# The second Hadamard transform of a feed-forward as three elementwise levels and a 128x128 f32 product, in five stages

### What does this kernel compute?

```python
def _layernorm(x, axis=-1, eps=1e-05):
    m = jnp.mean(x, axis=axis, keepdims=True)
    v = jnp.var(x, axis=axis, keepdims=True)
    return (x - m) / jnp.sqrt(v + eps)
...
def act_quant(x):
    scale = 127.0 / jnp.clip(jnp.max(jnp.abs(x), axis=-1, keepdims=True), EPS)
    q = jnp.clip(jnp.round(x * scale), -128.0, 127.0) / scale
    return x + jax.lax.stop_gradient(q - x)
...
def h_bitlinear(x, w):
    xq = act_quant(fwht(x))      # fwht: Walsh-Hadamard transform over the last axis, times 1/sqrt(n)
    wq = weight_quant(w)         # -1, 0 or 1 times the mean of |w|
    return jnp.einsum('bsh,oh->bso', xq, wq)
gate = h_bitlinear(hidden_states, w_gate)          # 256 -> 1024
up = h_bitlinear(hidden_states, w_up)              # 256 -> 1024
return h_bitlinear(jax.nn.silu(gate) * up, w_down) # 1024 -> 256, its fwht is the "second Hadamard"
...
x = x + _L0_ffn_ref(_layernorm(x, axis=-1), ...)
```

### What was edited?

The feed-forward's pipeline has five stages (a to e) in place of four.

- Second Hadamard: VectorE multiplies silu by up in two halves, one of them in place in PSUM, and does level 1 into `h1`. GpSimd does levels 2 and 3 on 128x512 tiles (`h2`, `h3`), eight operations for each pair. TensorE does the other seven with a 128x128 f32 matrix: 8 products for each block of 128 tokens, 16 for each pair, each with 128 columns and its own output. The high and low parts, the 512x512 matrix, its load and its cast are gone.
- First Hadamard: the raw x is turned; the mean is taken off one column afterwards (`centre`), and the inverse deviation multiplies the scales. ScalarE no longer writes the normalised x; the quantised pair is turned in f32 and cast to bf16 as it leaves PSUM.
- PSUM: up has two banks, used in turn; the first transform shares one bank with its transposes; the down products go to the banks of the second Hadamard.
- The steps go through the blocks in the order 0, 2, 1, 3, and the semaphores of the second half are kept for each block of the pair. The down product and the residual of a pair are now in the stage of its second Hadamard, or the one after.

The diff, cut to its core:

```diff
         had256 = sb("had256", [P, KC, C])
-        had512 = sb("had512", [P, FQ, 512], F32R)
+        had128 = sb("had128", [P, P])
         ones = sb("ones", [P, P])
...
-            w_junk = had_f[:, :]
+            w_junk = ph.enter_context(nc.sbuf_tensor("w_junk", [P, NW], F32))[:, :]
...
                 sp.dma_start(had256[:, :, :], t["h256"].rearrange("(k p) n -> p k n", p=P)).then_inc(s_ffc, 16)
-                sp.wait_ge(s_wabs, 3)
-                sp.dma_start(had_f[:, :], t["h512"]).then_inc(s_ffc, 16)
-                with sp.Fori(1, NB // 2) as j:
-                    load(2 * j, 0)
-                    load(2 * j + 1, 1)
+                sp.dma_start(had128[:, :], t["h128"]).then_inc(s_ffc, 16)
...
-            turn, hx = bank[0], bank[1]
-            turn_q = turn[:, 0:256].bitcast(BF16)
-            turn_s = turn[:, 256:512]
-            gate, up = wide[:, 0, 0:512], wide[:, 0, 512:1024]
-            down = [bank[0][:, 0:C], bank[1][:, 0:C]]
...
+            turn = hx = bank[0]
+            turn_s = bank[0][:, 0:TOK]
+            gate, up = wide[:, 0, 0:512], (wide[:, 0, 512:1024], bank[1][:, :])
+            down = [wide[:, 1 + i, 0:C] for i in range(2)]
+            names = "st6 mv ve rstd t x3T hx fix am amc rcp qs fac qm dg tq ts qT srow g u z sl hp bf".split()
...
-                    nc.gpsimd.tensor_tensor(h_lo[p][:, j::FQ, :], hb[j % 2][:, :].rearrange("c (m t) -> c m t", m=2),
-                                            h_hi[p][:, j::FQ, :].bitcast(F32), ALU.subtract).then_inc(D["lo"], 1)
...
+                def level2(u, p, q, s):
+
+                    need(pool, D["bf"], 8 * u + 4 * (q + 1))
+                    need(pool, d_l3[s], 2 * u)
+                    nc.gpsimd.tensor_tensor(h2[:, q, s, :], h1[:, q, :], h1[:, q + 2, :],
+                                            ALU.subtract if s else ALU.add).then_inc(d_l2[q][s], 1)
+
+                def level3(u, p, s, o):
+
+                    need(pool, d_l2[0][s], u + 1)
+                    need(pool, d_l2[1][s], u + 1)
+                    need(pool, d_had[0], 2 * (u - 1))
+                    need(pool, d_had[1], 2 * (u - 1))
+                    nc.gpsimd.tensor_tensor(h3[p][:, s, o, :], h2[:, 0, s, :], h2[:, 1, s, :],
+                                            ALU.subtract if o else ALU.add).then_inc(d_l3[s], 1)
...
+                    nc.gpsimd.tensor_scalar(ve[p][:, :], mv[p][:, :, 1], LN_EPS, None, ALU.add).then_inc(D["ve"], 1)
...
+                    nc.gpsimd.tensor_tensor(rstd[p][:, :], ve[p][:, :], neg_half[:, 0:2], ALU.pow).then_inc(D["rstd"], 1)
...
+                    nc.gpsimd.tensor_tensor(dg[p][:, :].rearrange("t (i s) -> t i s", i=2), spread(ident[:, :], 1, 2),
+                                            spread(amc[p][:, :], 2, P), ALU.mult).then_inc(D["dg"], 1)
...
+                def body(a, b, c, d, e):
+                    if e is not None:
+                        level2(*e, 1, 0)
+                    if c is not None:
+                        deviation(*c)
+                    if e is not None:
+                        level3(*e, 0, 1)
+                        level2(*e, 1, 1)
+                    if c is not None:
+                        diagonals(*c)
+                    if e is not None:
+                        level3(*e, 0, 0)
+                        level3(*e, 1, 1)
+                        level3(*e, 1, 0)
+                    if d is not None:
+                        level2(*d, 0, 0)
+                        level2(*d, 0, 1)
...
-                pipeline(pool, NP, 4, NP, body)
+                pipeline(pool, NP, 5, NP, body)
...
-                    nc.scalar.copy(h_hi[p][:, j::FQ, :], hb[j % 2][:, :].rearrange("c (m t) -> c m t", m=2)).then_inc(D["hi"], 1)
...
-                            nc.scalar.activation(xn[p][:, i, :], x_res[:, 2 * u + i, :], ACT.Identity,
-                                                 scale=rstd[p][:, i:i + 1], bias=shift[p][:, i:i + 1]).then_inc(D["xn"], 1)
...
-                        nc.scalar.activation(qb[p][:, :], qm[p][:, :], ACT.Identity, bias=round_m[:, :]).then_inc(D["qb"], 1)
...
+                def body(a, b, c, d, e):
+                    if a is not None:
+                        rows_of_x(*a)
+                    if b is not None:
+                        silu(*b, 1)
+                    if e is not None:
+                        scale2(*e, 0)
+                    if b is not None:
+                        silu(*b, 2)
+                    if e is not None:
+                        turned2(*e, 0)
+                    if a is not None:
+                        quantised(*a, 0)
+                        quantised(*a, 1)
+                    if e is not None:
+                        scale2(*e, 1)
+                    if a is not None:
+                        turned(*a)
+                    if b is not None:
+                        silu(*b, 3)
+                    if a is not None:
+                        scale_rows(*a)
+                    if e is not None:
+                        turned2(*e, 1)
+                    if a is not None:
+                        silu(*a, 0)
+                pipeline(act, NP, 5, NP, body)
...
+                def turn_x(u, p):
+                    need(pe, D["srow"], u)
+                    for k in range(KC):
+                        for i in range(2):
+                            c = (2 * k + i) * P
+                            mm = nc.tensor.transpose(turn[:, c:c + P], x_res[:, 2 * u + i, k * P:k * P + P], ident[:, :])
+                    mm.then_inc(D["t"], 1)
+
+                def transform(u, p):
+                    need(pe, D["x3T"], u + 1)
+                    for i in range(2):
+                        for k in range(KC):
+                            mm = nc.tensor.matmul(hx[:, i * C:(i + 1) * C], x3T[p][:, (2 * k + i) * P:(2 * k + i + 1) * P],
+                                                  had256[:, k, :], start=(k == 0), stop=(k == KC - 1))
+                    mm.then_inc(D["hx"], 1)
...
+                def product(u, p, j, w, dst):
+                    for m in range(2):
+                        blk = STEPS[j] + FQ * m
+                        for k in range(KC):
+                            mm = nc.tensor.matmul(dst[:, m * TOK:(m + 1) * TOK],
+                                                  w[:, k * FF + blk * P:k * FF + blk * P + P],
+                                                  q_T[p][:, k * TOK:(k + 1) * TOK], start=(k == 0), stop=(k == KC - 1))
+                    return mm
...
-                    for w, dst, s_free, s_done in ((w_tern[0], gate, "z", "g"), (w_tern[1], up, "h", "u")):
...
+                    need(pe, D["z"], 4 * u + j)
+                    product(u, p, j, w_tern[0], gate).then_inc(D["g"], 1)
+
+                def ups(u, p, j):
+                    if j == 0:
+                        need(pe, D["qT"], u + 1)
+                    need(pe, D["bf"], 2 * (4 * u + j - 1))
+                    product(u, p, j, w_tern[1], up[j % 2]).then_inc(D["u"], 1)
...
+                def hadamard(u, p, i, s):
+
+                    need(pe, d_l3[s], 2 * (u + 1))
+                    need(pe, d_yo[i], u)
+                    for o in range(2):
                         for m in range(2):
...
-                        for m in range(2):
-                            for part, a in enumerate((h_hi, h_lo)):
-                                mm = nc.tensor.matmul(wide[:, 1 + i, m * 512:(m + 1) * 512],
-                                                      a[p][:, j + FQ * m, i * P:(i + 1) * P], had512[:, j, :],
-                                                      start=(j == 0 and part == 0), stop=(j == FQ - 1 and part == 1))
...
+                            blk = 4 * m + 2 * s + o
+                            mm = nc.tensor.matmul(wide[:, 1 + i, blk * P:(blk + 1) * P],
+                                                  h3[p][:, s, o, m * TOK + i * P:m * TOK + (i + 1) * P], had128[:, :],
+                                                  start=True, stop=True)
+                    mm.then_inc(d_had[i], 1)
...
+                def body(a, b, c, d, e):
+                    if a is not None:
+                        turn_x(*a)
+                    if b is not None:
+                        ups(*b, 0)
+                    if e is not None:
+                        hadamard(*e, 1, 0)
+                    if b is not None:
+                        gates(*b, 2)
+                    if e is not None:
+                        hadamard(*e, 1, 1)
+                    if a is not None:
+                        transform(*a)
+                    if e is not None:
+                        turn2(*e, 0)
+                    if b is not None:
+                        ups(*b, 1)
+                        gates(*b, 3)
+                        ups(*b, 2)
+                    if e is not None:
+                        project_down(*e, 0)
+                    if a is not None:
+                        turn_q(*a)
```

(176 more changed lines are left out.)

354 lines of the change are left out of this document (90 added, 264 removed).

### Where does the old version spend its time?

The page is one execution under the profiler, slowest core; times in us unless marked ns, Lnnn a source line. Parts: engine busy times, 40 slices in busy tenths (PEclk is TensorE's granted clock), DMA queues, the critical chain, the costliest instruction groups (busy, mean ns, idle before and its releaser), DMA issues. The chain is left out here.

```text
span 462.6 us, 7493 instructions
## 1 busy us (share of the span) xinstructions
PE 383.4 (83%) x2290; PEld 252.8 (55%) x2306; DVE 331.9 (72%) x865; ACT 258.3 (56%) x482; POOL 152.0 (33%) x161
## 2 busy tenths in 40 slices
PE   2578899999999999999997714778999999989795
PEld 1345455565554665555643302456777777768573
DVE  4374769877779787797877362568889898897742
ACT  1133676456775667756575222555675585755642
POOL 1221345334553335443341111133433333332310
PEclk9776999999999999999998566569999999999998
DMA  8930003000000000000000000000000000000001
GB/s 233 314 118 1 0 2 104 11 13 11 14 0 13 12 13 13 12 2 11 13 13 11 0 1 2 0 0 0 3 13 11 24 11 14 13 12 24 11 25 34
DMA packets 13642, 13.14 MB, mean 28 GB/s; under 512 B 2004, under 2 KB 12884, under 8 KB 13476
## 3 DMA queue, kind: packets, MB, share of 16 engines
q1 hardware_dynamic: 13604, 12.67, 9.1%
HBM read 10.57 MB, written 2.10 MB: 27 GB/s over the span
## 5 line engine op out<-in xcount | busy, mean ns | idle before, releaser
L884 POOL TENSOR_TENSOR c_h_lo<-c_hb,c_h_hi 128x512 fp32r<-128x512 f32 x32 | 40.8, 1274 | 72.0 <-ACT c_h_hi L927 66.7
L1022 PE MATMUL wide<-had,c_h_hi 128*128 128x512 f32 x128 | 54.0, 422 | 7.5 <-ACT c_q2T L938 7.5
L1022 PE MATMUL wide<-had,c_h_lo 128*128 128x512 f32 x128 | 51.2, 400 | 0.0
L1008 PE MATMUL wide<-c_q_T,w_tern_all 128*128 128x256 bf16 x256 | 38.3, 292 | 8.3 <-DVE c_hh L1120 6.9
L296 POOL TENSOR_TENSOR a_qk<-a_rot_c,a_rot_s 128x320 f32<-128x320 f32 x16 | 15.4, 962 | 72.6 <-DVE a_rot_s L677 72.6
L302 POOL TENSOR_TENSOR a_split_q<-a_qk,a_split_q 128x256 fp32r<-128x256 f32 x16 | 33.8, 2111 | 15.3 <-ACT a_split_k L394 15.3
L921 ACT ACTIVATE c_sl<-c_z 128x512 f32<-128x512 f32 x32 | 20.1, 628 | 29.4 <-DVE c_z L1111 29.3
L776 DVE TENSOR_TENSOR x_res<-x_res,bank 128x256 f32<-128x256 f32 x16 | 6.8, 422 | 40.9 <-PE bank L597 36.2
L1008 PEld LDWEIGHTS wide<-c_q_T,w_tern_all 128*128 128x128 bf16 x256 | 24.2, 103 | 20.7 <-DVE c_hh L1120 9.3
L586 PE MATMUL bank<-w_o,a_att 128*128 128x256 f32 x128 | 33.3, 405 | 1.9 <-issue 1.1
L563 PE MATMUL wide<-a_g_diag,a_row_sb 40*128 40x512 f32 x64 | 31.7, 615 | 2.6 <-DVE a_g_diag L696 2.6
(11 more groups left out here) (168 smaller groups left out, 1009.6 us busy)
## 6 DMA issues: line engine op xcount, KB each, us to landing
x_res<-in_x SPq DMA_DIRECT2D x4, 512.0 KB, 6.2
b_vT<-in_ctxT SPq DMA_DIRECT2D x16, 128.0 KB, 2.3
out<-c_yo SPq DMA_DIRECT2D x16, 128.0 KB, 1.7
w_raw_all<-in_wg SPq DMA_DIRECT2D x1, 1024.0 KB, 7.4
w_raw_all<-in_wu SPq DMA_DIRECT2D x1, 1024.0 KB, 9.8
w_raw_all<-in_wd SPq DMA_DIRECT2D x1, 1024.0 KB, 12.3
had_f<-in_h SPq DMA_DIRECT2D x1, 1024.0 KB, 4.9
w_o_raw<-in_Wo SPq DMA_DIRECT2D x4, 128.0 KB, 6.3
```

Source lines behind the costliest of these rows:

```text
L884: nc.gpsimd.tensor_tensor(h_lo[p][:, j::FQ, :], hb[j % 2][:, :].rearrange("c (m t) -> c m t", m=2), h_hi[p][:, j::FQ, :].bitcast(F32), ALU ...
L1008: mm = nc.tensor.matmul(dst[:, m * TOK:(m + 1) * TOK], w[:, k * FF + blk * P:k * FF + blk * P + P], q_T[p][:, k * TOK:(k + 1) * TOK], star ...
L1022: mm = nc.tensor.matmul(wide[:, 1 + i, m * 512:(m + 1) * 512], a[p][:, j + FQ * m, i * P:(i + 1) * P], had512[:, j, :], start=(j == 0 and ...
```

### How long did it take before?

| | before |
|---|---|
| median of three runs | 469.18 us (467.71 to 471.06) |
| span of the profiled execution | 462.6 us |
| TensorE busy | 383.4 us, 83% |
| VectorE busy | 331.9 us, 72% |
| ScalarE busy | 258.3 us, 56% |
| GpSimd busy | 152.0 us, 33% |

### Did it help?

Change in run time: -5.0%.

The changed kernel takes 445.99 us, median of four runs (443.03 to 448.15), against 470.12 us for the kernel before (467.71 to 472.23, four runs): a ratio of 0.950, 95% interval 0.944 to 0.957. The profiled execution spans 441.2 us, against 462.6. Executions of one kernel lay 1 to 3% apart, the longer ones with a lower granted clock in parts, so every ratio here is taken without those over 1.5% above the kernel's fastest, and rounds are read where the clock stands at 1.00 if nothing else is said.

The account below looks back on a forecast made before the run. TensorE was taken to bound the round, VectorE just behind. With the round at 17 us, 14 us saved over 7 rounds and about 2 in the start, less about 4 in the drain, gave 457 us, range 443 to 471.

Parts of the forecast that it names:

- 14 us saved in the rounds: Steady feed-forward: 2 us saved in each of 7 rounds, 14 us in all.
- TensorE falls to about 14 us: Feed-forward round: TensorE's work drops from about 17.6 us, losing 32 wide products and gaining 16 narrow f32 ones.
- one new product takes 0.25 us: Second Hadamard: an f32 product of 128 columns estimated at 0.25 us, 4 us for all 16.
- the round then becomes 17 us: Steady feed-forward: the round falls from 19.09 us to 17, saving 2 us over each of 7 rounds.
- VectorE was put at 16 us: Feed-forward round: VectorE sheds little, from 16.6 to 16 us, as splitting the silu product costs about half a microsecond.
- a shorter start, about 2 us: Start of the feed-forward: about 2 us gained because no normalised x has to be written.
- the drain, 4 us longer: End of the feed-forward: about 4 us longer, as the last pair passes six GpSimd operations and one more stage.
- the 675 ns operation of level 1 waits on the product just ahead: VectorE's level 1, second Hadamard: the wait for the product just ahead disappears, so 675 ns should near 417 ns.
- the operation nears 417 ns: VectorE's level 1, second Hadamard: the 675 ns operation should fall to near 417 ns.
- The named way to end slower: GpSimd's 128x512 f32 operations take 2 us, not 1.27; 19 us per round, 476 us; slower by over 1%: 0.14.

### Why was the prediction right in sum, and where its steps missed?

The forecast was 457 us with a range of 443 to 471, and faster by over 1% at 0.7; measured were 445.99 us against 470.12, 24.1 us faster where 13 were foreseen. Direction and range held, the range with 3 us to spare. It is the sum of three terms: 14 us saved in the rounds, 2 in the start, 4 lost in the drain. In the profiles the rounds, from silu's first input of the first pair to that of the last, saved 29.3 us, the start saved 2.9 and the drain lost 7.9. So the rounds were foreseen at half of their gain and the drain at half of its loss, and the second miss hides part of the first.

**The main cause.** TensorE has less to do. The second Hadamard of a pair takes 16 f32 products of 128 columns (3.6 us) in place of 32 products of 512 columns (about 8 us), and TensorE's busy time in a steady round fell from 17.8 to 14.4 us; the round fell from 19.09 to 15.79 us. With each of the new products issued twice, which brings TensorE back to 17.7 us of a round, the kernel took 466.03 us, 0.992 of the kernel before: about four fifths of the gain are gone. In that kernel's profile 8.2 us more stand in the five rounds from the third pair to the last, and 13.0 us more in the drain, where every product lies on the one chain that is left.

The saving does not come through by itself. With half of the old products left out of the kernel before, TensorE lost 3.3 us per round and the round only 1.1 (458.73 us), as TensorE then waited 1.27 us for up's single bank and 1.27 and 0.62 us for other banks, and VectorE already had 16.4 us of work in the 17.99 of the round. And the changed kernel with one bank for up took 472.04 us: the whole gain is gone, by 4.2 us of waits for that bank in a round, which made it 2.6 us longer, and by a lower granted clock in the rounds that followed.

What the new order, the banks and the fifth stage do at equal TensorE work is the difference between the kernel before and the one with the products issued twice. The start is 2.9 us shorter, the first two rounds 10.0 (25.54 us for 35.53) and the five after them 11.1 (84.66 for 95.78, a steady one 17.99 for 19.09), and the drain is 20.9 us longer (59.25 for 38.33), so that only 4 us of the time are left. Only up's second bank was tested by itself; how the rest divides between the order, the other banks and the fifth stage is open.

**Right: TensorE falls to about 14 us, and one new product takes 0.25 us.** It measured 14.4 over a whole round (14.1 by the 20 us stretches that the forecast used) and 0.224.

**Missed in size: "the round then becomes 17 us".** VectorE was put at 16 us, and another microsecond was added with no reason given. VectorE's part is 15.8 us, and it is busy for 15.76 of 15.79 us: nothing is to be added. That VectorE is the bound, and not a loop through TensorE, the reduction and the residual, was seen by leaving out three quarters of level 1: the round went to 14.42 us. That 15.8 came near 16 is in part luck. The forecast let level 1 get rid of a delay of 1.0 us per round; it did, but the factor grew from 0.68 to 1.29 us and one scale operation from 0.16 to 0.65, both beside GpSimd's added operations.

**Right in size: a shorter start, about 2 us.** From the last update of x before the feed-forward to silu's first input it took 16.41 us before and 13.48 after, 2.9 less. Before, TensorE's first turn waited for the normalised x and started 4.5 us after that update; now it starts 0.75 us after it, as it reads the raw x. In the profiled executions the part before the feed-forward happened to end 2.9 us later after than before, so that silu's first input stands at 292.96 us in both and the gain can be overlooked.

**Missed: the first two rounds.** They lost 10.0 of 35.5 us, and the forecast counted them as ordinary rounds, 2 us each. Fewer TensorE columns do not explain it: with the new products issued twice the two rounds took 25.54 us, and with half of the old ones left out 35.44. In the changed kernel they hold no product of the second Hadamard, where 34 records of it stood before: the fifth stage moves that work to the drain. The granted clock was also higher in the first of them, 0.77 for 0.60; its share is open.

**Missed in size and in its reason: the drain, 4 us longer.** It is 7.9 us longer from silu's input of the last pair to the end. The forecast put it down to six GpSimd operations and one stage. GpSimd's operations hardly count: cut to an eighth of their columns, they leave a drain of 45.46 us for 46.24, and the last pair's 9.29 us as they were. What it left out is that four pairs go through the drain where three did, and that they go one after the other, as each pair's second Hadamard now waits until the residual ahead has read the down product in the same bank. This last is read from the chain of waits; no kernel with a bank of its own for the down product was run.

**Wrong in its reason: the 675 ns operation of level 1 waits on the product just ahead.** In the steady rounds of the kernel before, its median is 426 ns and one in four takes 1.45 us.

The first line is from its tile's summary between 340 and 400 us (shortest, median and longest ns), the others from the timelines of VectorE and GpSimd, all of the kernel before:

```profile
L1125 DVE TENSOR_TENSOR c_hb<-c_hh x13: 424/426/1449, 341.0 to 398.2; 128x256 f32<-128x256 f32 x13
...
372.37 1.45 DVE L1125 TENSOR_TENSOR c_hb<-c_hh 128x256 f32<-128x256 f32 x1
...
372.26 1.28 POOL L884 TENSOR_TENSOR c_h_lo<-c_hb,c_h_hi 128x512 fp32r<-128x512 f32 x1 [2.30 <-ACT c_h_hi L927]
```

The long one ends 0.3 us after the GpSimd operation beside it. The mean hid the two cases. In the kernel before this is a coincidence in time; a run of the changed kernel shows the cause. The forecast that the operation nears 417 ns came true (414) for another reason than the one given: level 1 now reads one operand from PSUM. With both operands in SBUF the changed kernel took 463.40 us, two of the eight operations of a round taking 1.44 and 1.48 us. The Trainium skill, SBUF — State Buffer, section "SBUF: two separate sides", calls the port pair that VectorE and GpSimd share "an exclusive lock, not a bandwidth split", taken by a VectorE operation with two SBUF inputs; the trace agrees, 1.44 us against 0.41.

**The named way to end slower did not occur.** It was that GpSimd's operations take 2 us instead of 1.27 beside a busy VectorE. They took 1269 and 1272 ns, as the four before (1274). The coupling runs the other way, and its cost is small here: 1.5 us of VectorE's round, in the factor (1.29 for 0.21 us) and a scale operation (0.65 for 0.24). With GpSimd's levels shortened the kernel took 440.88 us and the round 14.31.

### What carries over to other kernels?

Work taken off the busiest engine pays only as far as the order and the buffers let it: here 1.1 of 3.3 us per round came through in the old order, with one PSUM bank between product and reader, and 2.2 of 3.3 in the new one with two, until the next engine was full. Ask for the round's next full engine as well; the round came to that engine's own busy time within 2% here. An added stage shortens the first rounds and lengthens the drain, so count both, and look in the drain for a bank that makes the pairs wait for each other. Measure a start from the end of what runs ahead of it, and not from the beginning of the execution. When an operation's mean lies far from its neighbour's of the same shape, look at minimum, median and maximum before giving a reason, and at what GpSimd does in that moment; a VectorE operand left in PSUM kept the operation clear of GpSimd here.

### What did the runs show of the hardware?

- A VectorE operation held by GpSimd counts as busy. In the changed kernel VectorE's 15.76 of 15.79 us contain 1.5 us in which it only waits: the factor, two columns wide, takes 1.29 us with GpSimd's 1.27 us operation beside it and 0.21 without. The multiplications and level 1, which have an operand in PSUM, and the reduction kept their times (408 to 424 ns, 1.21 us) with GpSimd busy for 13 to 15.5 of 20 us.
- In the kernel with one bank for up, TensorE's granted clock went from 1.00 to a mean of 0.83 after a stretch with 13.95 of 20 us busy; the round grew from 18.42 to 20.36 us. The lower clock came on top of the waits; that it came from them is read from the order in time, and no run tested it.
